# Score maxima of a head pair by one reduction over six blocks, and one join per batch

**Profiler page.** The page is one execution under the profiler, slowest core; times in us unless marked ns, Lnnn a source line. Parts: engine busy times, 40 slices in busy tenths (PEclk is TensorE's granted clock), DMA queues, the critical chain, the costliest instruction groups (busy, mean ns, idle before and its releaser), DMA issues.

```text
span 761.7 us, 15793 instructions
## 1 busy us (share of the span) xinstructions
PE 665.4 (87%) x6054; PEld 416.8 (55%) x6130; DVE 701.5 (92%) x1177; ACT 553.4 (73%) x987; POOL 563.7 (74%) x606
## 2 busy tenths in 40 slices
PE   2466888999999999999999999999999999787672
PEld 2455665656565665666665656565656565443220
DVE  6998696999999999999999999999999999997983
ACT  4978888887869696878787878788787857374330
POOL 5588897877878787878787878788787876565351
PEclk9878999999999999999999999999999999999986
DMA  9789775696575657574756584946465655041221
GB/s 290 191 201 187 158 148 102 125 190 122 139 115 133 120 130 133 128 126 107 145 115 131 98 164 83 174 83 167 83 162 102 142 87 124 8 103 26 62 65 46
DMA packets 151209, 95.52 MB, mean 125 GB/s; under 512 B 115327, under 2 KB 121855, under 8 KB 151135
## 3 DMA queue, kind: packets, MB, share of 16 engines
q1 hardware_dynamic: 148974, 92.68, 57.6%
q0 software_dynamic: 576, 1.45, 0.6%
q10 hardware_dynamic: 1584, 0.39, 0.3%
HBM read 31.59 MB, written 9.83 MB: 54 GB/s over the span
## 4 chain that ended last, share of the span: by engine, by line
DVE 54%; ACT 15%; issue 12%; PE 10%; POOL 5%; DMA 2%; ACTq 0%; SPq 0%; DVEq 0%; POOLq 0%; another core or an unknown queue 0%
DVE mx L1687 8%; DVE room L1773 7%; DVE room L1554 6%; DVE mx L1686 5%; PE pair L726 4%; DVE tm L1780 3%; DVE rsum L1691 3%; DVE cx L1735 3%; DVE room L1798 3%; DVE room L1756 3%; ACT PT L1334 2%; DVE room L1558 2%; POOL x L607 2%; POOL PT L587 2%; ACT L1334 2%
## 5 line engine op out<-in xcount | busy, mean ns | idle before, releaser
L603 POOL TENSOR_TENSOR room<-room,up_scale 128x512 f32<-128x512 f32 (+1 forms) x96 | 132.6, 1388 | 42.9 <-ACT room L1359 40.4
L587 POOL TENSOR_SCALAR_AFFINE_SELECT PT<-PT 128x512 f32<-128x512 f32 x128 | 84.5, 678 | 40.5 <-ACT PT L1334 40.2
L1359 ACT ACTIVATE room<-room,sx 128x512 f32<-128x512 f32 (+1 forms) x96 | 65.2, 681 | 57.9 <-DVE room L1756 57.2
L1334 ACT ACTIVATE PT<-pair 128x768 f32<-128x768 f32 x128 | 98.9, 817 | 8.0 <-PE pair L958 7.0
L726 PE MATMUL pair<-WdT,room 128*128 128x512 bf16 x349 | 84.6, 391 | 18.4 <-DMA room<-room 12.8
L726 PE MATMUL pair<-WgT,room 128*128 128x512 bf16 (+1 forms) x370 | 88.4, 361 | 8.1 <-DMA room<-room 4.3
L726 PE MATMUL pair<-WuT,room 128*128 128x512 bf16 (+1 forms) x369 | 89.0, 363 | 2.5 <-DVE room L1756 1.9
L726 PE MATMUL pair<-xT,WqTh 128*128 128x256 bf16 x512 | 87.1, 273 | 1.7 <-ACT exact L1146 1.7
L1364 ACT ACTIVATE room<-room 128x512 bf16<-128x512 f32 (+1 forms) x96 | 54.7, 586 | 45.3 <-DVE room L1773 44.3
L1687 DVE TENSOR_REDUCE mx<-pair 128x2 f32<-128x512 f32 x128 | 86.9, 679 | 0.0
L726 PE MATMUL pair<-xT,WqTl 128*128 128x256 bf16 x256 | 69.8, 272 | 0.0
(11 more groups left out here) (137 smaller groups left out, 1948.7 us busy)
## 6 DMA issues: line engine op xcount, KB each, us to landing
xin<-in_x_dram SPq DMA_DIRECT2D x16, 512.0 KB
K<-kh SPq DMA_DIRECT2D x32, 256.0 KB
Q<-qh SPq DMA_DIRECT2D x32, 256.0 KB
x<-in_x_dram SPq DMA_DIRECT2D x16, 512.0 KB, 4.3
out_dram<-x SPq DMA_DIRECT2D x16, 512.0 KB, 3.1
K<-kl SPq DMA_DIRECT2D x16, 256.0 KB
Q<-kl SPq DMA_DIRECT2D x16, 256.0 KB
room<-in_L_ffn_w_down_dram SPq DMA_DIRECT2D x4, 704.0 KB, 7.4
```

Of the source, the lines that this page charges most:

```text
L587: pool.affine_select(out=view, in_=view, compare_op=ALU.is_ge, fill=0.0, base=0, pattern=[[0, 2], [0, 2], [1, P]], channel_multiplier=-1). ...
L603: pool.tensor_tensor(g, g, up_scale[:, chunk(n)[1]], ALU.mult).then_inc(slw_done, 1)
L1334: act.activation(head_columns(ring(b, c), 0, 384), head_columns(shifted_pair[c][:, :], 0, 384), ACT.Exp, scale=SCALE).then_inc(exp_done, 1)
L1359: act.activation(g, g, ACT.Silu, scale=sx[:, chunk(n)[0]:chunk(n)[0] + 1]).then_inc(silu_done, 1)
```

**Timings so far.**

| what | value |
|---|---|
| time, median of 3 (lowest to highest) | 765.31 us (764.86 to 766.76) |
| span of the profiled execution | 761.7 us, mean granted clock 0.967 |
| TensorE busy | 665.4 us (87%) |
| VectorE busy | 701.5 us (92%) |
| ScalarE busy | 553.4 us (73%) |
| GpSimd busy | 563.7 us (74%) |
| VectorE's share of the chain that ended last | 54% |

**Reference program.**

```python
qp = q @ Wq.T
kv = latent_kv @ Wkv_expand.T
...
scores = jnp.einsum('bhqd,bhkd->bhqk', qh, kh) * inv_sqrt_d
causal = jnp.tril(jnp.ones((sq, sk), dtype=bool))
scores = jnp.where(causal, scores, jnp.finfo(scores.dtype).min)
attn = jax.nn.softmax(scores, axis=-1)
out = jnp.einsum('bhqk,bhkd->bhqd', attn, vh)
```

**Change tried.**

`mx` gets a third column per head. The two reductions of a head pair become one, over six blocks of 128 columns. A new VectorE step, once per batch, takes the larger of columns 1 and 2; GpSimd waits for it instead of the eighth `max_done`, and reads `mx` through a view of two of the three columns.

```diff
-        mx = sb("mx", [P, NH, TT])
+        mx = sb("mx", [P, NH, TT + 1])
...
             def max_parts(b):
-                pool.wait_ge(max_done, 8 * b + 8)
-                m = mx[:, :, :].rearrange("p h t -> p (h t)")
-                chained(pool.tensor_copy(m_parts[:, 0, :], m))
-                chained(pool.tensor_tensor(m_rest[:, :], m, m_parts[:, 0, :], ALU.subtract))
+                pool.wait_ge(max_joined, b + 1)
+                m = mx[:, :, 0:TT]
+                high, rest = m_parts[:, 0, :].rearrange("p (h t) -> p h t", t=TT), m_rest[:, :].rearrange("p (h t) -> p h t", t=TT)
+                chained(pool.tensor_copy(high, m))
+                chained(pool.tensor_tensor(rest, m, high, ALU.subtract))
...
-                dve.tensor_reduce(mx[:, heads, 0], head_columns(w, 0, P), AX.X, ALU.max)
-                dve.tensor_reduce(mx[:, heads, 1], head_columns(w, P, 3 * P), AX.X, ALU.max).then_inc(max_done, 1)
+                blocks = head_columns(w, 0, 3 * P).rearrange("p h (n s) -> p h n s", s=P)
+                dve.tensor_reduce(mx[:, heads, :], blocks, AX.X, ALU.max).then_inc(max_done, 1)
+
+            def maxima_joined(b):
+                dve.wait_ge(max_done, 8 * b + 8)
+                dve.tensor_tensor(mx[:, :, 1], mx[:, :, 1], mx[:, :, 2], ALU.max).then_inc(max_joined, 1)
...
                 at(k + 1, maxima, 7)
+                at(k + 1, maxima_joined)
```

More of the change, by code:

```diff
@@ L201, in gated_block_kernel @@
         v_made, v_done = sem("v_made"), sem("v_done")
-        s_made, max_done, parts_done = sem("s_made"), sem("max_done"), sem("parts_done")
+        s_made, max_done, max_joined, parts_done = sem("s_made"), sem("max_done"), sem("max_joined"), sem("parts_done")
         mT_turned, mT_done = sem("mT_turned"), sem("mT_done")
```

**Forecast.** VectorE and TensorE together bound the steady part; 0.48 to 0.52 us saved per batch less 0.2 for the join, net 0.3 over 16 batches, is 4.8 us, taken as 4.5: 760.8 us, range 757.5 to 764.2.

**Outcome.** The kernel needs nearly the same time, 0.31% less.

| | before | after |
|---|---|---|
| time, median of 20 runs each | 765.12 us (763.2 to 766.95) | 762.34 us (759.87 to 765.07) |
| ratio of the times, 95% interval | | 0.9969 (0.9960 to 0.9978) |
| span of the profiled execution | 761.7 us | 761.8 us |
| VectorE busy | 701.5 us | 698.0 us |
| first reciprocal of the sums (first batch) starts at | 95.91 us | 98.57 us |

The kernel is faster by 0.22 to 0.40%, 1.7 to 3.1 us; 2.4 us by the ratio (2.8 us between the medians). The forecast was 4.5 us. The two profiled spans agree although the times do not: the trace of after starts its first batch 2.66 us later and wins 2.29 us of it back. In the last experiment the kernel before starts as late as that too, so the late start does not come from the change.

The account below looks back on a forecast made before the run.

Parts of the forecast that it names:

- one VectorE start less per head pair: VectorE's maxima: one 768-column reduction steps 0.87 us instead of 0.93, saving 0.48 to 0.52 us per batch.
- TensorE could follow: Steady part: a shorter VectorE list shortens a batch as long as TensorE can use its idle time.
- the 1.04 us in 40: TensorE's idle time between 380 and 420 us, where it was read as busy 38.96 us of 40.
- blocks cost nothing: Merged reduction: blocks are free; the rival, 0.065 us per block, gives 793 us, chance a few in a hundred.
- The price of the join: Added VectorE instruction per batch: 0.11 us waiting for the last reduction plus 0.07 step, 0.18, say 0.2 us.
- Net 0.3 us per batch, 16 batches: Whole kernel: start savings less the join, over all 16 batches, gain 4.8 us.
- 0.3 us for waits and the first and last batches together: Part of the 4.8 us lost to TensorE or GpSimd waits and the first and last batches, leaving 4.5.
- the maxima would still come 0.2 to 0.3 us earlier: Last maximum comes 0.5 us earlier, so joined maxima reach GpSimd and TensorE's transpose 0.2 to 0.3 us earlier.

Follow-up runs that it names:

- the last experiment: The kernel before, unchanged, profiled again for its start alone: first reciprocal at 98.88 us, span 763.5 us, period 39.88 us.

**Why the prediction missed half of its gain, though its range held.**

The prediction gave 760.8 us (757.5 to 764.2) and 80% to faster by over 0.3%. The measured 762.34 us lie inside, the direction is right, and the gain by the ratio of the times is 2.4 us (1.7 to 3.1) instead of 4.5. Whether it exceeds 0.3% is not settled: it is 0.22 to 0.40%. A period below is the time between two successive batches' reciprocals of the softmax sums, one VectorE instruction per batch; the join is the small VectorE instruction per batch that takes the larger of two columns of `mx`.

**The main cause of the gain: one VectorE start less per head pair, in batches whose period VectorE's list sets.** From the start of one reduction over 768 columns to the start of the next instruction is 0.87 us, where the two old ones took 0.93. The merge alone is worth 0.47 us of a batch's period: 39.87 us before, 39.40 with the merged reduction and no join (which leaves one block of keys out of the maximum); 40.10 us with two reductions and a join, 39.63 with the merged one and a join. The prediction said 0.48 to 0.52. The small rest is a new wait of 0.03 us. In the kernel after TensorE's scores for the last pair end where VectorE would already take them. TensorE's timeline, the last matmul of that pair:

```profile
460.65 0.22 PE L890 MATMUL pair<-K,Q 125*128 125x128 bf16 x1
```

It ends at 460.87 us, and VectorE's reduction starts at 460.90. The last four reductions in a row take 3.50 us (read in the kernel without the join), not 4 x 0.865 = 3.46.

That TensorE could follow held, though the prediction took its idle time from a trace with missing matmul records: the 1.04 us in 40 were too many. Without the join TensorE kept up with a period of 39.40 us.

**That blocks cost nothing** held: with the six blocks read by two reductions, the one with four results took 681 ns, and the old one with two results 679.

**The price of the join** was put at 0.18, "say 0.2" us; it is 0.22 to 0.23, measured three ways: left out of the kernel after, the period falls from 39.63 to 39.40 us; added to the kernel before, it rises from 39.87 to 40.10; and in the timeline the last four reductions with it take 3.72 us, without it 3.50. More than half of it (0.13) is the wait for the last reduction to land, which the prediction put at 0.11; the join's own step is 0.09 instead of 0.07. So the net of a middle batch is 0.24 us, not 0.30.

**"Net 0.3 us per batch, 16 batches" is the step that failed,** and by both of its factors. 16 x 0.24 would still be 3.8 us. Between the first and the last reciprocal the traces give 588.90 and 589.17 us for the kernel before, 586.61 and 587.32 for the kernel after: 1.6 to 2.6 us in 15 periods. In the first pair of traces the ten periods from the fourth to the fourteenth batch win 2.5 us; the first two win nothing, the third loses 0.44 us, and in the second pair of traces it loses 1.48. In the batch that begins near 168 us, VectorE's first reduction in the kernel before, and then in the kernel after:

```profile
171.42 0.43 DVE L1686 TENSOR_REDUCE mx<-pair 128x2 f32<-128x256 f32 x1 [0.28 <-PE pair L889]
```

```profile
174.51 0.96 DVE L1688 TENSOR_REDUCE mx<-pair 128x6 f32<-128x768 f32 x1 [0.73 <-PE pair L890]
```

0.28 us of waiting for TensorE's scores became 0.73; in the second traces of each it was 0.07 and 1.55. VectorE came there 5.4 us behind the batch's reciprocal in all four traces, so, counted from the reciprocal, it is TensorE that was later. Just before those scores TensorE's weight loads waited for a transfer, again before and then after:

```profile
168.82 0.55 PEld L726 LDWEIGHTS pair<-WgT,room 128*128 128x128 bf16 x4 [0.47 <-DMA room<-room]
```

```profile
171.92 0.55 PEld L727 LDWEIGHTS pair<-WgT,room 128*128 128x128 bf16 x4 [0.91 <-DMA room<-room]
```

In the kernel without the join the weight loads waited longer still, 1.10 us, and yet VectorE waited only 0.32 us. So this transfer alone does not explain the loss, and the cause stays open.

A second, smaller loss lies near the end, in both traces of after: at 627 us VectorE stands idle for 0.46 us before L1761, where 0.10 is usual, and the one period there is 0.11 us longer than in the kernel before. The profile names VectorE's own earlier instruction as what it waited for, but that one had ended 0.46 us before, so this cause is open too.

What the traces of all variants do show is that both losses go with the join. The third period is 40.04 to 40.25 us in the three traces without a join (the kernel before twice, the merged reductions alone) and 40.45 to 41.52 in the five with one. The period near the end is as long as its neighbours in those three, and 0.24 to 0.36 us longer than they are in those five. So, like against like, a join cost 0.47 to 0.58 us in the period near the end instead of 0.23, and 0.20 to 1.44 in the third. The prediction allowed 0.3 us for waits and the first and last batches together, and its rows of the period came from the stretch from 380 to 420 us alone.

**That the maxima would still come 0.2 to 0.3 us earlier** for GpSimd held: its first cast starts 15.26 us behind the batch's reciprocal before, and 15.02 after. No gain is seen from it: VectorE's list accounts for the period, and GpSimd's third small step takes 1.59 us beside VectorE's long L1798 (L1803 after) in both kernels.

The start is not part of the gain. The first profiled execution of the kernel before began its first batch at 95.91 us and that of after at 98.57, with a mean granted clock of 0.90 and 0.83 between 50 and 100 us. A second profile of the kernel before began it at 98.88 with 0.82. So the late start that hides the gain in the two profiled spans is a difference between executions and not between the kernels.

**What to carry to other kernels.**

On an engine whose list sets the period, count starts: here an instruction cost a fixed 0.06 us beside its elements, but a small dependent one placed right behind its producer cost 0.23, so at these prices a merge that needs a join must save at least four starts. Multiply a per-batch gain by the batches in which that engine is the limit, read from the periods, and not by all batches. Before moving a step on one engine, look at what its follower on GpSimd will run beside.

**What the runs showed of the hardware.**

- More results of a reduction cost almost nothing here: 128 partitions x 768 columns from PSUM take 950 ns with six results; 512 columns take 679 ns with two and 681 with four.
- GpSimd's cast of 32 columns took 0.21 us, but 1.59 us when it started just behind VectorE's `scalar_tensor_tensor` of 1408 columns; and that VectorE `tensor_tensor` of 1408 columns took 1.62 us, but 2.13 when it started beside a GpSimd `tensor_tensor` of 512 columns. With the join moved behind the next VectorE instruction (0.60 us) the join cost 0.14 us a batch less, but the period rose by 0.37 us, from 39.63 to 40.00. That each engine holds the other up is read from the times and not shown by an experiment.
- The same program's first batch was ready at 95.9 us in one execution and at 98.9 in another, so one trace of each kernel did not tell the starts or spans apart to 3 us; the period that most middle batches repeat agreed between two executions to 0.01 us (39.87 and 39.88, 39.63 and 39.62).
